# Moving work between the vector, scalar and GpSimd engines: h in natural order, norm statistics from accumulated sums, both scale products on GpSimd

## The diff under test

The 16 members of a block of h now lie side by side (natural order), for `hid`, `val`, `grid` and `qh`, and the weights are laid out to match. The high product of h with its scales moves from VectorE to GpSimd, which now makes both. The norms' statistics no longer use `bn_stats`/`bn_aggr`: the sum of a row comes out of the instruction that writes the row (the residual of A, the addition of y) or, for N, out of a pass of ScalarE; GpSimd turns it into minus the mean; ScalarE squares the row less its mean with an accumulated sum; GpSimd makes variance and inverse root. The addition of y is in four instructions instead of two. The high part of C is made by ScalarE. The order lists of all engines are rewritten.

```diff
 # GpSimd
-            def norm(unit, var, neg, rstd, nmr, ln, done, xhat):
-                pool.wait_ge(ln.sem, ln.at(unit, 10))
+            def mean(unit, sums, neg, done, xhat):
+
                 if not first(unit):
                     pool.wait_ge(xhat.sem, xhat.at(unit - 1, T))
+                g.tensor_tensor(neg[:], sums[:], minus_share[:], ALU.mult).then_inc(done.sem, 1)
+
+            def norm(unit, sq, var, neg, rstd, nmr, squared, done, up=1.0):
+                pool.wait_ge(squared.sem, squared.at(unit, T))
+                g.tensor_scalar(var[:], sq[:], up ** -2.0 / DM, LN_EPS * up ** -2.0, ALU.mult, ALU.add).then_inc(done.sem, 1)
+                pool.wait_ge(done.sem, done.at(unit, 2))
                 g.tensor_tensor(rstd[:], var[:], minus_half[:], ALU.pow).then_inc(done.sem, 1)
...
-                g.tensor_tensor(val[:, t % 2].rearrange("p (i b) -> p i b", b=HB),
-                                hid[:, t, :].rearrange("p (i b) -> p i b", b=HB),
-                                recip[:, t * HB:(t + 1) * HB].unsqueeze(1).broadcast_to([P, BLOCK, HB]),
+                g.tensor_tensor(val[:, t % 2].rearrange("p (b i) -> p b i", i=BLOCK),
+                                hid[:, t, :].rearrange("p (b i) -> p b i", i=BLOCK),
+                                recip[:, t * HB:(t + 1) * HB].unsqueeze(2).broadcast_to([P, HB, BLOCK]),
                                 ALU.mult).then_inc(val_ready.sem, 1)
...
+            def high_h(q, t):
+                if not first(q):
+                    pool.wait_ge(th_out[t % 2].sem, th_out[t % 2].at(q - 1, 16 * (t // 2 + 1)))
+                pool.wait_ge(grid_h.sem, grid_h.at(q, 2 * t + 2))
+                pool.wait_ge(scale_hi_ready.sem, scale_hi_ready.at(q, t // 2 + 1))
+                g.tensor_tensor(qh[:, t, 0, 0:F].rearrange("p (b i) -> p b i", i=BLOCK),
+                                grid[:, t % 2].rearrange("p (b i) -> p b i", i=BLOCK),
+                                scale_hi[:, t * HB:(t + 1) * HB].unsqueeze(2).broadcast_to([P, HB, BLOCK]),
+                                ALU.mult).then_inc(qh_hi.sem, 1)
...
 # VectorE
-            def stats(unit, src, st, mv, var, neg, ln, norm, up=1.0):
-                for t in range(T):
-                    v.bn_stats(st[:, t, :], src[:, t, :]).then_inc(ln.sem, 1)
...
-                for t in range(T):
-                    v.bn_aggr(mv[:, t, :], st[:, t, :]).then_inc(ln.sem, 1)
-                dve.wait_ge(ln.sem, ln.at(unit, 2 * T))
-                v.tensor_scalar(var[:], mv[:, :, 1], LN_EPS, up ** -2.0, ALU.add, ALU.mult).then_inc(ln.sem, 1)
-                v.tensor_scalar(neg[:], mv[:, :, 0], -1.0, None, ALU.mult).then_inc(ln.sem, 1)
...
-                v.tensor_reduce(amax[:, t * HB:(t + 1) * HB], hid[:, t, :].rearrange("p (i b) -> p b i", b=HB), AX.X, ALU.max,
+                v.tensor_reduce(amax[:, t * HB:(t + 1) * HB], by_block(hid[:, t, :], HB), AX.X, ALU.max,
                                 apply_absolute_value=True).then_inc(qh_step.sem, 1)
...
-            def high_h(q, t):
...
-                v.tensor_tensor(qh[:, t, 0, 0:F].rearrange("p (i b) -> p i b", b=HB),
...
-                v.scalar_tensor_tensor(dst[:, t, :], dn_ps[:], down_back[:, 0:1], src[:, t, :],
-                                       ALU.mult, ALU.add).then_inc(ffn_done.sem, 1)
+                v.scalar_tensor_tensor(dst[:, t, :], dn_ps[:], down_back[:, 0:1], src[:, t, :], ALU.mult, ALU.add,
+                                       accum_out=None if sums is None else sums[:, t:t + 1]).then_inc(ffn_done.sem, 1)
...
-                v.tensor_scalar(C_parts[0:N, seq % 2, :], gu_ps[ROW_C:PR, 0, :], b_C[0:N, :], None,
-                                ALU.add).then_inc(C_step.sem, 1)
...
-                for b in range(G):
-                    v.tensor_tensor(x_c[:, 2 * b:2 * b + 2, :], x_s[:, 2 * b:2 * b + 2, :],
-                                    y_ps[:, b, :].rearrange("p (t d) -> p t d", d=DM), ALU.add).then_inc(y_done.sem, 1)
+                for t in range(T):
+                    v.scalar_tensor_tensor(x_c[:, t, :], y_ps[:, t // 2, t % 2 * DM:(t % 2 + 1) * DM], 1.0, x_s[:, t, :],
+                                           ALU.mult, ALU.add, accum_out=c_sum[:, t:t + 1]).then_inc(y_done.sem, 1)
...
 # ScalarE
+            def sums(it):
+                act.wait_ge(x_loaded.sem, x_loaded.at(it, 16))
+                for t in range(T):
+                    a.activation(f_xh[:, t, :], x_in[:, t, :], ACT.Identity,
+                                 accum_out=n_sum[:, t:t + 1]).then_inc(n_summed.sem, 1)
+
+            def squares(unit, src, neg, xh, sq, norm, squared):
+                act.wait_ge(norm.sem, norm.at(unit, 1))
+                for t in range(T):
+                    a.activation(xh[:, t, :], src[:, t, :], ACT.Square, bias=neg[:, t:t + 1],
+                                 accum_out=sq[:, t:t + 1]).then_inc(squared.sem, 1)
...
+            def high_C(seq):
...
+                a.activation(C_parts[0:N, seq % 2, :], gu_ps[ROW_C:PR, 0, :], ACT.Identity,
+                             bias=b_C[0:N, :]).then_inc(C_hi.sem, 1)
```

More of the change, by code:

```diff
@@ L28 @@
     "PE": """
[L29 to L33, removed]
@@ L34 @@
-    S.w28 S.w29 R.z0 S.p24 S.c13 C.dn2 S.p25 S.c14 S.p26 S.p27 S.w30 S.w31 S.p28 S.p29 S.c15 C.dn3 S.p30 S.p31
+    S.c0 S.k0 A.gu0 S.k1 S.w0 S.w1 S.e0 S.w2 S.e1 A.gu1 A.gu2 S.w3 S.w4 A.gu3 S.c1 S.w5 S.w6 S.p0 S.p1 S.w7
+    A.gu4 S.c2 A.gu5 S.c3 S.p2 S.p3 S.p4 S.p5 S.w8 S.w9 A.gu6 S.c4 A.gu7 C.gu0 S.w10 S.c5 S.p6 S.w11 S.p7 C.gu1
+    S.w12 S.w13 A.dn0 S.p8 S.c6 C.gu2 S.w14 A.dn1 S.p9 C.gu3 S.p10 S.w15 S.w16 C.gu4 S.w17 S.p11 S.w18 S.c7
+    A.dn2 S.w19 A.dn3 S.p12 C.gu5 C.gu6 C.gu7 S.c8 S.w20 S.p13 S.w21 S.p14 S.p15 S.c9 C.dn0 S.w22 S.w23 S.p16
@@ L40 @@
[L40 to L44, removed]
+    S.k0 S.k1 S.g0 S.g1 S.p0 A.hid0 S.p1 C.xa0 C.xa1 A.hid1 S.g2 C.xs0 A.am0 A.hid2 S.g3 S.g4 S.p2 S.p3 C.xm0
@@ new lines @@
+    S.g5 C.xm1 S.g6 A.hid3 A.am1 A.qs0 A.hid4 S.p4 S.p5 S.g7 C.qy0 C.qy1 A.qm0 A.qm1 S.p6 S.p7 S.g8 A.hid5 A.am2
+    A.hid6 S.g9 S.p8 A.hid7 S.p9 C.hid0 A.am3 A.qs1 S.g10 S.g11 S.p10 S.p11 A.qm2 S.g12 A.qm3 C.hid1 S.p12
+    A.res0 S.g13 C.hid2 A.res1 S.p13 S.g14 C.am0 C.hid3 C.am1 S.g15 S.g16 C.qs0 S.g17 S.p14 S.p15 A.res2 C.qm0
+    S.g18 C.qm1 C.hid4 A.res3 C.hid5 C.am2 C.hid6 S.g19 C.hid7 C.am3 S.p16 C.qs1 S.p17 S.g20 S.g21 C.qm2 S.p18
+    S.p19 S.g22 S.g23 S.p20 S.p21 S.g24 S.g25 C.res0 S.p22 N.xa0 N.xa1 S.p23 N.xs0 C.qm3 R.cb0 R.tb0 R.sc0 S.p24
@@ L50 @@
-    C.gu6 R.ln0 C.gu7 S.d19 S.d20 S.d21 S.b12 S.d22 S.d23 C.sh1 R.xh0 R.xt0 C.ah2 N.ln0 S.d24 S.d25 C.ah3 S.d26
-    R.rb0 S.b13 S.b14 S.b15 S.d27 S.d28 S.d29 S.d30 S.d31 N.ax0 N.ax1 R.z0
+    S.b0 S.b1 S.b2 S.d0 S.d1 C.sq0 S.d2 A.gu0 C.ln0 A.gu1 A.gu2 S.d3 S.d4 S.d5 S.d6 S.b3 C.ax0 S.d7 C.ax1 A.gu3
+    A.gu4 S.b4 S.b5 A.sh0 A.ah0 A.ah1 A.gu5 S.d8 S.d9 S.d10 A.gu6 S.b6 S.b7 A.gu7 S.b8 C.gu0 S.d11 S.d12 A.ah2
+    S.d13 S.d14 A.ah3 A.sh1 C.gu1 C.gu2 C.gu3 S.d15 S.d16 S.d17 S.d18 S.b9 S.b10 C.sh0 S.d19 S.d20 S.d21 C.ah0
@@ L57 @@
-    N.xv1 C.qp3 N.mx0 N.mx1
+    S.bl0 C.mn0 S.bl1 C.ln0 S.bl2 S.bl3 S.bl4 S.bl5 C.xv0 C.xv1 S.bl6 C.mx0 S.bl7 C.mx1 A.mv0 A.mv1 A.sl0 A.mh0
+    A.mh1 A.qv0 A.qp0 A.qp1 S.bl8 S.bl9 A.mv2 A.mv3 A.qv1 A.sl1 A.mh2 A.mh3 A.qp2 A.qv2 A.qp3 A.qv3 S.bl10
+    S.bl11 S.bl12 C.mv0 C.mv1 C.sl0 C.mh0 R.mn0 C.mh1 C.qp0 C.qv0 R.ln0 C.qp1 C.mv2 C.mv3 N.mn0 C.sl1 C.qv1
+    C.mh2 N.ln0 S.bl13 S.bl14 S.bl15 C.qp2 C.qv2 C.mh3 N.xv0 N.xv1 C.qp3 C.qv3 N.mx0 N.mx1 R.xl0
     """,
     "SP": """
-    S.keep0 C.tx0 C.tx1 A.ht0 A.ht1 A.ht2 A.ht3 N.load0 C.ht0 C.ht1 C.ht2 C.ht3 N.tx0 C.store0 N.tx1
+    C.tx0 S.keep0 A.ht0 C.tx1 A.ht1 A.ht2 A.ht3 N.load0 C.ht0 C.ht1 C.ht2 C.ht3 N.tx0 N.tx1 C.store0
@@ L148, in macaron_program @@
         minus_half = sb("minus_half", [P, T])
+        minus_share = sb("minus_share", [P, T])
         wgu = sb("wgu", [P, G, 2, 2 * F], F16)
@@ L192, in macaron_program @@
         x_out = sb("x_out", [P, T, DM])
-        f_stats = sb("f_stats", [P, T, 6])
-        f_mv = sb("f_mv", [P, T, 2])
+        c_sum = sb("c_sum", [P, T])
+        n_sum = sb("n_sum", [P, T])
+        f_sq = sb("f_sq", [P, T])
         f_var = sb("f_var", [P, T])
@@ L223, in macaron_program @@
         hid = sb("hid", [P, T, F])
-        s_stats = sb("s_stats", [P, T, 6])
-        s_mv = sb("s_mv", [P, T, 2])
+        a_sum = sb("a_sum", [P, T])
+        s_sq = sb("s_sq", [P, T])
         s_var = sb("s_var", [P, T])
@@ L262, in macaron_program @@
         stored = count("stored", 16)
-        f_ln = count("f_ln", 10)
-        f_norm = count("f_norm", 2)
+        n_summed = count("n_summed", T)
+        f_squared = count("f_squared", T)
+        f_norm = count("f_norm", 4)
         f_xhat = count("f_xhat", T)
@@ L288, in macaron_program @@
         ffn_done = count("ffn_done", T)
-        s_ln = count("s_ln", 10)
-        s_norm = count("s_norm", 2)
+        s_squared = count("s_squared", T)
+        s_norm = count("s_norm", 4)
         s_xhat = count("s_xhat", T)
```

(96 more changed lines are left out.)

49 lines of the change are left out of this document (16 added, 33 removed).

## The computation

```python
def fp4_quant_dequant(x):            # blocks of 16 along the last dim
    xb = x.reshape(shape[:-1] + (shape[-1] // BLOCK, BLOCK))
    scale = jnp.maximum(jnp.max(jnp.abs(xb), axis=-1, keepdims=True) / 6.0, 1e-12)
    idx = jnp.searchsorted(_MID, jnp.abs(xb / scale))
    return (_GRID[idx] * jnp.sign(xb) * scale).reshape(shape)
def ffn(x, w_gate, w_up, w_down):    # 256 -> 704 -> 256
    h = silu(fp4_linear(x, w_gate)) * fp4_linear(x, w_up)
    return fp4_linear(h, w_down)
def ssm(x, ...):                     # N = 16 states per channel
    Bm, Cm = split(x @ W_in + b_in)
    dt = clip(softplus((x @ W_dt1 + b_dt1) @ W_dt2 + b_dt2), 1e-7, 1e6)
    A_bar = exp(A * dt); B_barX = expm1(A * dt) / (A * dt) * dt * Bm * x
    h = scan(h -> A_bar * h + B_barX)            # along the tokens
    return sum(h * Cm, -1) + D * x
x = x + 0.5 * ffn(layernorm(x))
x = x + ssm(layernorm(x))
x = x + 0.5 * ffn(layernorm(x))
```

## Baseline

| | |
|---|---|
| time, median of 3 runs | 3940.95 us (3935.68 to 3943.92) |
| the profiled execution | 3939.07 us, its span 3937.3 us |
| TensorE busy | 3345.5 us (85%) |
| VectorE (DVE) busy | 3663.4 us (93%) |
| ScalarE (ACT) busy | 2735.2 us (69%) |
| GpSimd (POOL) busy | 2834.5 us (72%) |
| granted TensorE clock, mean | 0.956 |
| one `bn_aggr` (L774) | 158 ns |
| one high part of C (L882) | 751 ns |

### Profiler output for the unedited kernel

The page is one execution under the profiler, slowest core; times in us unless marked ns, Lnnn a source line. Parts: engine busy times, 40 slices in busy tenths (PEclk is TensorE's granted clock), DMA queues, the critical chain, the costliest instruction groups (busy, mean ns, idle before and its releaser), DMA issues. The chain is left out here.

```text
span 3937.3 us, 79115 instructions
## 1 busy us (share of the span) xinstructions
PE 3345.5 (85%) x28716; PEld 2377.4 (60%) x28716; DVE 3663.4 (93%) x6091; ACT 2735.2 (69%) x5258; POOL 2834.5 (72%) x2296
## 2 busy tenths in 40 slices
PE   0478988988998888889889888988889988888985
PEld 0256666666666666666666666666666666666663
DVE  6489999999999999999999999999999999999995
ACT  0267777777677777777777777777777777777772
POOL 1447777787777778777777877777877777787755
PEclk9789999999999999999999999999999999999997
DMA  1111222222222222222222122222222222322212
GB/s 30 28 32 43 56 47 49 57 44 52 52 55 52 47 60 41 55 52 55 49 49 60 40 56 52 47 52 55 44 52 56 51 52 47 60 42 54 47 37 45
DMA packets 583041, 192.04 MB, mean 49 GB/s; under 512 B 544061, under 2 KB 578302, under 8 KB 582654
## 3 DMA queue, kind: packets, MB, share of 16 engines
q1 hardware_dynamic: 582654, 186.98, 23.3%
HBM read 19.16 MB, written 16.78 MB: 9 GB/s over the span
## 5 line engine op out<-in xcount | busy, mean ns | idle before, releaser
L1200 PE MATMUL gu_ps<-wgu,qxT 128*128 128x352 f16 x6144 | 1093.0, 329 | 197.5 <-DVE hid L823 94.8
L912 DVE TENSOR_TENSOR_SCAN state<-w_ps,decay 128x512 f32<-128x512 f32 x1024 | 1212.3, 1207 | 35.1 <-ACT decay L1104 22.8
L1200 PEld LDWEIGHTS gu_ps<-wgu,qxT 128*128 128x128 f16 x6144 | 587.2, 102 | 621.9 <-DVE hid L823 162.2
L1274 PE MATMUL w_ps<-bdif,x_parts 128*128 128x129 f16 (+1 forms) x12288 | 858.6, 224 | 78.6 <-DVE state L912 70.6
L1274 PEld LDWEIGHTS w_ps<-bdif,x_parts 128*128 128x128 f16 x12288 | 775.0, 100 | 170.7 <-issue 134.5
L1104 ACT ACTIVATE decay<-dt,A_sb 128x512 f32<-128x512 f32 x1024 | 677.8, 712 | 128.7 <-DVE state L912 101.1
L922 DVE SCALAR_TENSOR_TENSOR c_state<-state,inv_A,rep_ps 128x512 f32<-128x512 f32 x1024 | 726.2, 735 | 1.6 <-PE rep_ps L1284 0.4
L498 POOL TENSOR_TENSOR bdif<-dif,B_lo 128x516 f16<-128x516 f16 x512 | 531.6, 1055 | 188.9 <-PE w_ps L1274 188.9
L1092 ACT ACTIVATE bdif<-dif,B_tok 128x129 f16<-128x129 f16 x2048 | 629.1, 394 | 0.9 <-PE w_ps L1274 0.9
L1294 PE MATMUL y_ps<-ident,c_state 128*128 128x128 f32 x4352 | 605.4, 279 | 27.9 <-DVE c_state L922 27.9
L1214 PE MATMUL dn_ps<-wd,qhT 128*128 128x256 f16 (+1 forms) x4608 | 587.1, 277 | 36.6 <-DMA qhT<-qh 33.8
(11 more groups left out here) (153 smaller groups left out, 3695.5 us busy)
## 6 DMA issues: line engine op xcount, KB each, us to landing
x_in<-in_L_attn_x SPq DMA_DIRECT2D x32, 512.0 KB, 3.8
x_s<-x_a SPq DMA_DIRECT2D x32, 512.0 KB, 3.5
out<-x_out SPq DMA_DIRECT2D x32, 512.0 KB, 4.0
qhT<-qh SPq DMA_TRANSPOSE x256, 3.7
qxT<-qx SPq DMA_TRANSPOSE x128, 3.1
hid<-in_L_ffn_w_gate SPq DMA_DIRECT2D x2, 352.0 KB
bdif<-in_L_ffn_w_up SPq DMA_DIRECT2D x2, 352.0 KB
val<-in_L_ffn_w_down SPq DMA_DIRECT2D x1, 704.0 KB, 11.2
```

The costliest lines, as they stand in the source:

```text
L912: v.tensor_tensor_scan(state[:, n % 2, gi, :], w_ps[:, gi, :], decay[:, n % 2, gi, :], 0.0, ALU.add, ALU.mult).then_inc(state_ready.sem, 1)
L1200: last = te.matmul(gu_ps[:, m, 0:FH], qxT[:, t // 2, 4 * (t % 2) + xp * G + c], wgu[:, c, wp, a:a + FH], start=begin, stop=end)
L1274: last = te.matmul(w_ps[:, gi, t * P:t * P + wide], x_parts[:, seq % 2, xp, t, gi * P:(gi + 1) * P], bdif[:, n % NB, t, bp, 0:wide], start ...
```

## Expected

VectorE bounds the kernel before; relieved, it yields to TensorE's 102.4 us per sequence, which with 5 us of waits was given as 107.3. With 258 us for the program's ends, 258 + 32 x 107.3 = 3690 us, range 3570 to 3840.

## On the chip

New time over old: 0.9594, so faster.

The kernel after takes 3781.36 us (median of 4 runs, 3779.37 to 3783.84) against 3942.43 us for the kernel before beside it: a ratio of 0.9594, 95% interval 0.9577 to 0.9610, or 161 us less.

A forecast was written before the change was run, and what follows sets the result against it.

The forecast's parts named there:

- VectorE bounds the kernel: Steady stretch: VectorE, busy 967.7 of 1000 us and working 111.4 of each sequence's 115.1 us, sets the time.
- TensorE and GpSimd become as full and take over: Per sequence: with VectorE at about 95 us, TensorE at 102.4 and GpSimd at 101.5 become the limit.
- 5 us of waits: Per sequence: allowance because four engines that feed each other in fixed orders won't all run full.
- TensorE's 102.4 us: TensorE's work per sequence, expected to stay the same after the change.
- VectorE's relief: Work leaving VectorE, net of the additions of y: 16 us per sequence, to about 95 us.
- The block maximum: Maximum of h on VectorE, now reading neighbours: about 0.93 us each, eight saving 4.2 us per sequence.
- The statistics: The norms' twelve statistics leaving VectorE: 12 x 0.41 = 5.0 us saved per sequence.
- the additions of y in four pieces: VectorE adding y in four pieces with sums: returns about 1.5 us per sequence.
- 101.5 us per sequence: GpSimd's load after gaining eight products, 11.7 us, and about 1.5 us of small work for the norms.
- products that run slower with the scale repeated: GpSimd's products slower with the scale repeated along the innermost dimension: same slower end, 3986 us; slower given chance 0.06.
- ScalarE was priced at about 95 us: ScalarE's load per sequence after sixteen passes over 256 columns, 9.4 us, and C's high part, 0.7.
- The way it could have ended slower: GpSimd's 27 us idle per sequence: if only 12 are absorbed, 116.5 us per sequence, 3986 in all; slower given 0.06.

## Review

### Why the prediction was right in direction and 91 us too low

**The main cause.** The kernel before was about as slow as VectorE, busy 97% of the steady stretch, and the change took 409 us of work off VectorE (3663 to 3254 us busy); 249 us of that came back as idle time of VectorE, and 160 us is the gain (ratio 0.959). That less work on VectorE alone makes this kernel faster was shown with the block maximum cut to 2 of 16 members in the kernel before: 222 us less busy, no work added to another engine, and 117 us less time. With the natural order of h put alone into the kernel before, VectorE was busy 73 us less and the time fell by 57. That VectorE no longer sets the time after was shown with the same cut maximum in the kernel after: 103 us less busy, and 10 us slower. How the gain divides between the rest of the work that left VectorE and the new lists was not separated.

**The bound and the direction.** The prediction read that VectorE bounds the kernel, and that its relief ends when TensorE and GpSimd become as full and take over. The first half was right, and so was the size of the loads: after the change TensorE is busy 100.4, VectorE 99.2, GpSimd 96.2 and ScalarE 93.2 of 110.0 us per sequence. But neither TensorE nor GpSimd took over as a limit: with work taken off either, the kernel got slower (by 68 and by 74 us, told below). What came in their place were waits between the engines.

**The waits, the step that was mis-sized.** The sum put 5 us of waits, a guess without a row behind it, on top of TensorE's 102.4 us and so came to 107.3 us per sequence and 3690 us in all. (Added up exactly it is 107.4 and 3695; the difference is rounding.) TensorE needed 100.4 us, at a granted clock of 0.99 for 0.97 in the stretch, but 9.6 us stood beside it, and 258 + 32 x 110.0 makes 3778 of the measured 3781 us. Half of TensorE's idle time, 42.5 of 86.9 us in the stretch from 1500 to 2500 us, stands before its matmuls for gate and up, and VectorE's grew at the same place: its idle time before it multiplies gate and up went from 37 to 218 us, half waiting for ScalarE's gate and half for TensorE's product. By the program, TensorE writes the next gate only when ScalarE has read the last one, and the next up only when VectorE has multiplied the last one. The waits aren't only a price of the added work. With the block maximum cut in the kernel before, nothing was added to any engine, and still 222 us less of VectorE's work gave only 117 us.

**VectorE's relief.** The prediction said 16 us per sequence; it was 409 / 32 = 12.8. The rows of the work that went and came sum to 15.8 us, so the prices were nearly right in sum. The block maximum came as worked out from the reduction on x (0.93 us estimated, 0.88 measured). The statistics were counted at their mean duration, 5.0 us for twelve, where the busy time of the same row, 12.7 us for 36, gives 4.2; the additions of y in four pieces cost, with all read-outs of sums, 0.8 us more and not 1.5. What was missing is something else. VectorE's instructions overlap a little in the trace: its rows add up to 3955 us before and 3492 after, but it was busy for 3663 and 3254, so 55 us of what the rows lost was never busy time of its own. And some instructions that the change leaves alone took some 40 us longer in all, because they stretch when they meet a GpSimd instruction, and GpSimd is now busy 82% for 72%: the scales of h went from 346 to 428 ns, the high scales of x from 130 to 315 ns, the products of x from 441 to 480 and from 445 to 501 ns, 35 us in these four groups. This overestimate did not set the result, since VectorE ended with room.

**GpSimd.** The prediction had 101.5 us per sequence and it was 96.2, mostly as the natural order made the product with the reciprocal scale cheaper (1388 ns for 1703) and both scale products cost 1388 and 1376 ns for the 1458 that were priced. So its way to end slower by products that run slower with the scale repeated did not come true. Nor is GpSimd's load the limit: with 40 of the 44 blocks of the high product left out it worked 263 us less, and the kernel took 3856 us, 74 more. ScalarE was priced at about 95 us and took 93.2.

**The way it could have ended slower.** The prediction named it: GpSimd idles 27 us per sequence on chains that the new work lengthens rather than fills. With the same work in the order lists of before, it happened. GpSimd still idled 27.7 of 122.3 us, VectorE stood 856 us idle, 258 of them before one piece that waits for ScalarE and through it for GpSimd, and the kernel took 4176 us, 6% slower than before. The prediction gave the lists no price, and between two kernels with the same work they are worth 395 us. It is one way to set the new pieces into the old lists; a better one may cost less. Whether new lists alone would have helped the old work was not tried. So two conditions are shown: less work on the saturated engine, and lists that fit the moved work (in the kernel after GpSimd idles 13.8 us per sequence, not 27).

**Why the high product had to leave.** The prediction counted it as 4.1 us of VectorE's time per sequence for 11.7 of GpSimd's. In natural order it costs VectorE more: 883 ns for 509 with the layout alone changed, and 1375 ns with the product put back on VectorE in the kernel after, which then took 4086 us, 305 more. (Part of those 305 us can be the places that the product got in the lists; that was not separated.) Its scale is now repeated along the innermost dimension. By the rule in the Trainium skill, "VectorE: DVE Perf Modes", section "What auto-detection actually checks", the mode with two results per cycle needs every 16-bit operand to advance by one element, so the repeated scale loses it; the fastest of these products, 459 ns before and 826 ns in natural order, agree with that.

**What stays open.** What holds the kernel after at 110 us isn't one engine's load. Less work on GpSimd gave 74 us more, on VectorE 10 more, and on TensorE (a third of the matmuls of gate and up left out) 68 more. In the first and third VectorE's busy time rose, by 38 and 119 us, though it had no more to do, and in the third the mean granted clock was 0.945 for 0.974, with TensorE busy 84% for 91% of the steady stretch. A likely reading is that the lists fit the work that they were written around, and a lighter engine meets the others at other moments. How much of each loss is the stretching, the clock or the fixed order was not separated.

### What to carry to other kernels

Work taken off a saturated engine pays nearly in full only at first (57 of 73 us here) and less as the next engines fill (117 of 222, 160 of 409); beyond that, look for the chain that passes from engine to engine and count its waits, here 9.6 us of 110. Moving work between engines with fixed lists needs lists to match: the same work took 3781 or 4176 us. Before a layout is changed for one instruction, price every instruction that reads or writes the tile: of the maximum's gain of 146 us, the product that lost its fast form took 98 back.

### What the runs showed of the hardware

Some VectorE instructions wait for a GpSimd instruction that began before them: the fp16 product of x, with two inputs in SBUF, took 0.42 us alone and 2.35 us beside a GpSimd subtraction of 2.33 us, and ended 0.28 us after it. Instructions with one input in SBUF did so too: in the kernel after, behind its first 300 us, the bf16 instruction `magic` over 704 elements took 335 ns in the mean when no GpSimd instruction ran at its start and 588 ns when one did, up to 1528. Of all VectorE instructions there, 319 took over a quarter longer than the shortest of the same tiles, and each of them began while a GpSimd instruction ran. The scans and the products with an operand in PSUM, which make up most of VectorE's time, did not stretch (1206 to 1209 ns and 730 to 735 ns in every kernel), nor did the maxima and the reciprocals (880 and 703 ns in the mean, at most 889 and 704). GpSimd waits in its turn: its subtraction took 2.14 us, and 2.33 when it began during a product of x. The Trainium skill, "SBUF — State Buffer", section "Who interferes with whom", states this as an exclusive lock: whichever of the two begins first holds the shared ports for its whole instruction. The traces agree, in both directions, with the numbers above.

The 16-bit VectorE product of 704 elements took 459 ns at best with its scale laid out side by side, and 826 ns with the scale repeated along the innermost dimension. The VectorE maximum over members 44 elements apart took 1446 ns, and over neighbours 880 ns. An accumulated sum isn't free: its read-out is an instruction of its own, about 82 ns on VectorE and 187 ns on ScalarE, where the square of 256 columns took 496 ns.
